# Softmax units transposed by a product with a diagonal, and another order of work in the dispatch

### What is the reference?

```python
# mixture of experts: 8 experts x 128 slots, 256 tokens
logits = einsum('bnd,esd->bnes', xn, sn)
dispatch = softmax(logits, axis=1)                    # over the tokens
combine = softmax(logits.reshape(b, n, e * s), -1)    # over the slots
slots = einsum('bnd,bnes->besd', xn, dispatch)
h = gelu(einsum('besd,edh->besh', slots, w1) + b1, approximate=False)
eo = einsum('besh,ehd->besd', h, w2) + b2
out = einsum('bmd,bnm->bnd', eo.reshape(b, e * s, d), combine)

# second cross-attention: 16 heads of 64
attn = softmax(einsum('bqhd,bkhd->bhqk', q, k) * scale, axis=-1)
out = einsum('bhqk,bkhd->bqhd', attn, v).reshape(b, n, 1024) @ w_out + b_out
```

### What was edited?

The exponentials stay as they are. GpSimd makes a diagonal matrix of the inverse sums (identity times `row_inv`, 128 x 2 x 128), and TensorE transposes and scales by a product of the exponentials with it. The diagonals lie in the fourth buffer of `ex`, so the ring has three. In the dispatch, the low parts of the keys are made sooner, the first expert's w1 product stands behind the third unit's transposes, and the later slot products, the token maximum and the spread are put in another order.

```diff
@@ -74,7 +74,7 @@
     ACT_ORDER.remove(name)
     ACT_ORDER.insert(ACT_ORDER.index(late) + 1, name)
 DVE_ORDER.remove("rT")
-DVE_ORDER.insert(DVE_ORDER.index("kp0"), "rT")
+DVE_ORDER.insert(DVE_ORDER.index("kp2"), "rT")
 DVE_ORDER.remove("zT")
 DVE_ORDER.insert(DVE_ORDER.index("vp0"), "zT")
 ORDER = list(TASKS)
@@ -123,6 +123,7 @@
     HP = H // 2
     assert N == 256 and D == 256 and S == P and HD0 == 16 and HD1 == 64 and HT == 8 and E == 8
 
+    UNITS = 3
     U_SLOT = H
     U_HEAD1 = H + PAIRS
 
@@ -228,6 +229,7 @@
         combT = sb("combT", [P, 2, 2, N], F32R)
         eo_raw = sb("eo_raw", [P, 2, D], F32)
         eo_s = sb("eo_s", [P, 2, 2, D], F32R)
+        diag = ex[:, UNITS, :, :].rearrange("p i (q s) -> p i q s", s=P)
         h = ex[:, 0:2, :, :].rearrange("p a q n -> p (a q n)").rearrange("p (h s) -> p h s", s=S)
         with nc.sbuf_tensor("v1_lo", [P, NT, HP, 3, HD1], F32R) as v1_lo:
             pass
...
@@ -372,23 +374,22 @@
             return comb[:, k:k + 2, :] if u < U_HEAD1 else halves(bank(S0 + u % 2))
 
         def pe_unit_transposes(pe, u):
-            pe.wait_ge(norm_ready, u - U_SLOT + 1)
+            pe.wait_ge(diag_ready, u - U_SLOT + 1)
             at_least(pe, prob_lo_ready, u - U_SLOT - 1)
             dst = halves(bank(T0 + u % 2))
             for k in range(2):
                 for q in range(2):
-                    last = nc.tensor.transpose(dst[:, k, q * P:q * P + P], ex[:, u % 4, q, k * P:k * P + P], ident[:, :])
+                    last = nc.tensor.matmul(dst[:, k, q * P:q * P + P], ex[:, u % UNITS, q, k * P:k * P + P], diag[:, u % 2, q, :],
+                                            start=True, stop=True)
             last.then_inc(trans_ready, 1)
 
         def act_unit_exp(act, u):
             act.wait_ge(max_ready, u + 1)
-            if u < U_HEAD1:
-                act.wait_ge(pv_done, u - 3)
-            else:
-                at_least(act, trans_ready, u - U_SLOT - 3)
-                at_least(act, inv_ready, u - U_SLOT - 3)
+            act.wait_ge(pv_done, H)
+            at_least(act, trans_ready, u - U_SLOT - 2)
+            at_least(act, inv_ready, u - U_SLOT - 3)
             for q in range(2):
-                last = nc.scalar.activation(ex[:, u % 4, q, :], unit_scores(u)[:, q, :], ACT.Exp,
+                last = nc.scalar.activation(ex[:, u % UNITS, q, :], unit_scores(u)[:, q, :], ACT.Exp,
                                             bias=neg_max[:, u % 4, q:q + 1], accum_out=row_sum[:, u % 4, q:q + 1])
             last.then_inc(exp_ready, 1)
 
@@ -408,7 +409,7 @@
 
         def dve_unit_inv(dve, u):
             dve.wait_ge(exp_ready, u + 1)
-            at_least(dve, norm_ready, u - U_SLOT - 3)
+            at_least(dve, diag_ready, u - U_SLOT - 3)
             nc.vector.reciprocal(row_inv[:, u % 4, :], row_sum[:, u % 4, :]).then_inc(inv_ready, 1)
 
         def dve_lo(dst, full, hi):
@@ -422,11 +423,12 @@
             dve.wait_ge(pv_done, max(u - 1, U_SLOT))
             dve_lo(prob_lo[:, u % 2, :, :], halves(bank(T0 + u % 2)), prob_hi[:, u % 2, :, :]).then_inc(prob_lo_ready, 1)
 
-        def pool_unit_norm(pool, u):
+        def pool_unit_diag(pool, u):
+
             pool.wait_ge(inv_ready, u - U_SLOT + 1)
-            nc.gpsimd.tensor_tensor(ex[:, u % 4, :, :], ex[:, u % 4, :, :],
-                                    row_inv[:, u % 4, :].unsqueeze(2).to_broadcast([P, 2, N]),
-                                    ALU.mult).then_inc(norm_ready, 1)
+            at_least(pool, trans_ready, u - U_SLOT - 1)
+            nc.gpsimd.tensor_tensor(diag[:, u % 2, :, :], ident[:, :].unsqueeze(1).to_broadcast([P, 2, P]),
+                                    row_inv[:, u % 4, :].unsqueeze(2).to_broadcast([P, 2, P]), ALU.mult).then_inc(diag_ready, 1)
 
 
         def dve_stats(dve, r, x):
@@ -739,10 +741,13 @@
             pe_unit_transposes(pe, U_SLOT + 1)
             pe_slot_product(pe, 0)
             pe_unit_transposes(pe, U_SLOT + 2)
+            pe_hidden(pe, 0)
+            pe_slot_product(pe, 1)
+            pe_unit_transposes(pe, U_SLOT + 3)
             pe_token_max(pe)
-            pe_slot_product(pe, 1)
+            pe_slot_product(pe, 2)
             pe_token_spread(pe)
-            pe_unit_transposes(pe, U_SLOT + 3)
+            pe_slot_product(pe, 3)
 
         def pe_token_max(pe):
 
@@ -768,23 +773,23 @@
                 last = nc.tensor.matmul(bank(Y)[:, 2 * t:2 * t + 2], comb_b[:, 0, t * P:t * P + P], ones[:, :], start=True, stop=True)
             last.then_inc(csum_ready, 1)
 
+        def pe_hidden(pe, e):
+            pe.wait_ge(ring_loaded[slot_of(e)][0], 16 * uses(e))
+            pe.wait_ge(slot_copied, e // 2 + 1)
+            if e == 0:
+                pe.wait_ge(logit_copied, 2)
+            elif e == 1:
+                pe.wait_ge(prob_lo_ready, PAIRS)
+            w1 = slot_view(slot_of(e), 0, DT)
+            for hc in range(HT):
+                if e >= 2 and hc % 4 == 0:
+                    pe.wait_ge(gelu_done, (e - 2) * HT + hc + 4)
+                b = (S0 if e % 2 == 0 else T0) + hc // 4
+                last = products(bank(b)[:, hc % 4 * S:hc % 4 * S + S],
+                                [(w1[:, c, hc * P:hc * P + P], slots[:, c, e * S:e * S + S]) for c in range(DT)])
+                last.then_inc(h_ready, 1)
+
         def pe_experts(pe):
-            def hidden(e):
-                pe.wait_ge(ring_loaded[slot_of(e)][0], 16 * uses(e))
-                pe.wait_ge(slot_copied, e // 2 + 1)
-                if e == 0:
-                    pe.wait_ge(logit_copied, 2)
-                elif e == 1:
-                    pe.wait_ge(prob_lo_ready, PAIRS)
-                w1 = slot_view(slot_of(e), 0, DT)
-                for hc in range(HT):
-                    if e >= 2 and hc % 4 == 0:
-                        pe.wait_ge(gelu_done, (e - 2) * HT + hc + 4)
-                    b = (S0 if e % 2 == 0 else T0) + hc // 4
-                    last = products(bank(b)[:, hc % 4 * S:hc % 4 * S + S],
-                                    [(w1[:, c, hc * P:hc * P + P], slots[:, c, e * S:e * S + S]) for c in range(DT)])
-                    last.then_inc(h_ready, 1)
-
             def output(e):
                 if e < 2:
                     pe.wait_ge(slot_copied, PAIRS)
@@ -818,12 +823,9 @@
                                                 stop=e == E - 1 and i == 2, skip_group_check=True)
                 last.then_inc(comb_done, 1)
 
-            hidden(0)
-            pe_slot_product(pe, 2)
-            pe_slot_product(pe, 3)
             for e in range(E):
                 if e + 1 < E:
-                    hidden(e + 1)
+                    pe_hidden(pe, e + 1)
                 output(e)
                 if e > 0:
                     combine(e - 1)
@@ -1336,7 +1338,7 @@
             for t in range(NT):
                 last = nc.vector.tensor_scalar(xr[:, t, :], xc[:, t, :], r.root[:, 0, t:t + 1], None, ALU.mult)
             last.then_inc(xr_made, 1)
-            for name in ("rT", "kp0", "kp1"):
+            for name in ("kp0", "kp1", "rT", "kp2", "kp3"):
                 dve_task_lo(dve, name)
 
             def largest(dst, a, b):
@@ -1344,7 +1346,6 @@
 
             dve_unit_max(dve, U_SLOT)
             dve_unit_max(dve, U_SLOT + 1)
-            dve_task_lo(dve, "kp2")
             dve_unit_inv(dve, U_SLOT)
             dve_unit_max(dve, U_SLOT + 2)
             dve_unit_inv(dve, U_SLOT + 1)
@@ -1352,7 +1353,6 @@
             dve_unit_max(dve, U_SLOT + 3)
             dve_unit_lo(dve, U_SLOT)
             dve_unit_inv(dve, U_SLOT + 2)
-            dve_task_lo(dve, "kp3")
             largest(comb_b[:, :, :], comb[:, 4:6, :], comb[:, 6:8, :])
             dve.wait_ge(comb_max, 2)
             largest(comb_a[:, :, :], comb_a[:, :, :], comb_b[:, :, :])
@@ -1364,6 +1364,7 @@
             nc.vector.tensor_reduce(comb_stat[:, 0, :], bank(Y)[:, 0:N].rearrange("p (t n) -> p t n", t=NT), AX.X, ALU.max,
                                     negate=True).then_inc(cmax_ready, 1)
             dve_unit_lo(dve, U_SLOT + 2)
+            dve_unit_lo(dve, U_SLOT + 3)
             dve.wait_ge(cbc_ready, 1)
             nc.vector.tensor_copy(comb_b[:, 1, :], bank(Y)[:, N:2 * N]).then_inc(spread_copied, 1)
             dve.wait_ge(spread_copied, 1)
@@ -1371,8 +1372,6 @@
             for j in range(PAIRS):
                 nc.vector.tensor_tensor(comb[:, 2 * j:2 * j + 2, :], comb[:, 2 * j:2 * j + 2, :],
                                         comb_b[:, 1, :].unsqueeze(1).to_broadcast([P, 2, N]), ALU.add).then_inc(cshifted, 1)
-                if j == 1:
-                    dve_unit_lo(dve, U_SLOT + 3)
 
         def dve_wq_lo(dve, name):
             full, hi, lo = split_of(name)
@@ -1575,10 +1574,10 @@
             pool_root_guess(pool, r_norm, 4)
             pool.wait_ge(xr_hi_made, 1)
             pool_lo(xr_lo[:, :, :], xr[:, :, :], xr_hi[:, :, :]).then_inc(xr_lo_made, 1)
-            pool_unit_norm(pool, U_SLOT)
```

(11 more changed lines are left out.)

### Where does the old version spend its time?

How to read it: one execution, slowest core, us unless ns; L and a number is a source line. 1 busy time by engine, 2 the same in 40 slices (tenths; PEclk the granted TensorE clock), 3 DMA queues, 4 the chain that set the end, 5 groups by cost and what they waited for, 6 DMA issues and landing times.

```text
span 207.7 us, 3915 instructions; the slowest of 8 cores (204.5 to 207.7 us)
## 1 busy us (share of the span) xinstructions
PE 189.4 (91%) x1382; PEld 175.1 (84%) x1382; DVE 150.1 (72%) x299; ACT 128.7 (62%) x310; POOL 83.4 (40%) x82
## 2 busy tenths in 40 slices
PE   7898899999888799999999999999598799999983
PEld 7887789998778699999999999864586798998973
DVE  0836956889655976899986976967577959764683
ACT  2335754651248769974775876884539989856081
POOL 5795091192122510057330333663826467750100
PEclk9999999999999799999999999999969999999998
DMA  6464899944191002989799999999910000000001
GB/s 140 138 218 78 158 226 368 383 202 51 60 289 58 0 3 73 301 245 224 221 259 246 312 279 246 328 242 276 265 36 2 3 0 2 3 0 0 3 0 51
DMA packets 11492, 31.08 MB, mean 150 GB/s; under 512 B 2386, under 2 KB 8082, under 8 KB 8722
## 3 DMA queue, kind: packets, MB, share of 16 engines
q1 hardware_dynamic: 8018, 26.84, 43.8%
q0 software_dynamic: 2560, 3.15, 11.3%
q10 hardware_dynamic: 896, 0.85, 1.4%
HBM read 26.38 MB, written 0.26 MB: 128 GB/s over the span
## 4 chain that ended last, share of the span: by engine, by line
PE 63%; DVE 12%; issue 8%; DMA 6%; ACT 5%; POOL 3%; SPq 2%; DVEq 0%; POOLq 0%; ACTq 0%
PE bank L500 29%; PE bank L799 8%; PE bank L613 7%; DMA k_low<-k 6%; PE bank L896 3%; PE bank L380 3%; PE bank L521 2%; DVE prob_lo L415 2%; ACT ex L391 2%; PE bank L636 2%; PE bank L817 2%; SPq L1627 2%; PE bank L582 2%; PE bank L731 2%; DVE q L415 1%
## 5 line engine op out<-in xcount | busy, mean ns | idle before, releaser
L427 POOL TENSOR_TENSOR ex<-ex,row_inv 128x512 f32<-128x512 f32 x20 | 21.3, 1069 | 22.6 <-DVE row_inv L412 22.6
L500 PE MATMUL bank<-slots_sb,ring 128*128 128x128 f32 x256 | 30.0, 275 | 0.0
L500 PEld LDWEIGHTS bank<-slots_sb,ring 128*128 128x128 f32 x256 | 29.3, 192 | 0.0
L799 PE MATMUL bank<-w_s,h_s 128*128 128x256 f32 x192 | 25.0, 286 | 0.6 <-issue 0.6
L418 POOL TENSOR_TENSOR eo_s<-eo_raw,eo_s 128x256 fp32r<-128x256 f32 x7 | 8.3, 1187 | 41.2 <-ACT eo_s L1132 41.2
L799 PEld LDWEIGHTS bank<-w_s,h_s 128*128 128x128 f32 x192 | 23.5, 191 | 0.9 <-issue 0.9
L1121 ACT ACTIVATE ex<-bank,b_sb 128x128 f32<-128x128 f32 x64 | 17.9, 386 | 3.6 <-PE bank L500 3.6
L415 DVE TENSOR_TENSOR w_s<-ring,w_s 128x1024 fp32r<-128x1024 f32 x16 | 19.5, 1217 | 0.5 <-ACT w_s L1072 0.5
L391 ACT ACTIVATE ex<-bank,neg_max 128x256 f32<-128x256 f32 x32 | 14.9, 474 | 6.4 <-DVE neg_max L406 6.1
L1072 ACT ACTIVATE w_s<-ring 128x1024 fp32r<-128x1024 f32 x16 | 16.9, 1067 | 2.3 <-PE bank L799 2.1
L406 DVE TENSOR_REDUCE neg_max<-bank 128x2 f32<-128x512 f32 x16 | 11.0, 688 | 8.5 <-PE bank L500 8.4
(11 more groups left out here) (221 smaller groups left out, 508.8 us busy)
## 6 DMA issues: line engine op xcount, KB each, us to landing
ring<-in_w SPq DMA_DIRECT2D x16, 1024.0 KB, 10.8
k_both<-k POOLq DMA_DIRECT2D x8, 256.0 KB, 9.3
k_low<-k SPq DMA_DIRECT2D x8, 256.0 KB, 8.6
kv_raw<-in_w_kv SPq DMA_DIRECT2D x2, 768.0 KB, 15.4
sT_raw<-in_slotsT SPq DMA_DIRECT2D x1, 1024.0 KB, 6.5
slot_raw<-in_slots SPq DMA_DIRECT2D x1, 1024.0 KB, 17.8
b_sb<-in_b POOLq DMA_DIRECT2D x8, 128.0 KB, 9.0
ring<-in_w_q SPq DMA_DIRECT2D x1, 1024.0 KB, 16.5
```

The lines of the kernel that those rows point to most:

```text
L427: nc.gpsimd.tensor_tensor(ex[:, u % 4, :, :], ex[:, u % 4, :, :], row_inv[:, u % 4, :].unsqueeze(2).to_broadcast([P, 2, N]), ALU.mult).the ...
L500: last = nc.tensor.matmul(dst, l, r, start=i == 0, stop=i == len(prods) - 1)
L799: last = nc.tensor.matmul(bank(O0 + e % 2)[:, 0:D], l, r, start=hc == 0 and i == 0, stop=hc == HT - 1 and i == 2)
```

### What were the times without the change?

| what | value |
|---|---|
| time, median of 3 | 209.73 us (209.26 to 228.26) |
| the profiled execution | 209.51 us, span 207.7 us on its slowest core |
| PE busy | 189.4 us, 91% of the span |
| DVE busy | 150.1 us, 72% |
| ACT busy | 128.7 us, 62% |
| POOL busy | 83.4 us, 40% |
| chain that ended last | PE 63%, DVE 12%, issue 8%, DMA 6%, ACT 5%, POOL 3% |

### What was expected?

TensorE was taken as the engine nearest its limit where the change acts twice. The forecast summed 209.73 us, 5.5 us for the heads and 2 us net for the dispatch to 217.2 us, range 212.5 to 221 us.

### What happened to the run time?

Run time went up by 5.6%.

The kernel after takes 220.95 us (median of 4, 220.0 to 222.91). Its ratio to the kernel before in the same comparison is 1.056, 95% interval 1.044 to 1.068. On 209.73 us that ratio is a loss of 11.7 us (to 221.5 us); the two medians as they stand differ by 11.2 us. The profiled execution took 221.13 us, with a span of 219.3 us against 207.7 us. (The kernel before was disturbed in two of its four executions of that comparison; they are left out of the ratio.)

A forecast was written before the change was run, and what follows sets the result against it.

The forecast's parts named there:

- 5.5 us for the heads: Heads: eight instructions per unit instead of four add 7.5 us over 16 heads; idle time absorbs about 2 us.
- the path in the dispatch: Dispatch: token spread behind w1, third slot product and VectorE's low part; exponentials, GELUs, slot copies queue; first w2 product waits.
- the 2 us that were set against it: Heads: TensorE idle time, 1.16 and 0.47 us in two ten-us stretches, absorbs about 2 us with a shorter GpSimd step.
- the engine nearest its limit: Second attention: TensorE, busy 8.84 and 9.53 of 10 us; from the first expert on it hardly stops.
- the diagonal's 1.9 us repaid: Dispatch, four slot units: 1.9 us added, about repaid by low parts in idle VectorE time, shorter GpSimd waits, w1 filling gaps.
- late spread at +2 us net: Dispatch: the later token spread starts ScalarE's exponentials some 4 us later and delays the first w2 product; +2 us net.
- the clock only as a gain: Dispatch, strongest opposite case: w1 products keep TensorE at full clock, no delay reaches the experts; 212.3 us in all.

### Why the prediction missed

The prediction was 217.2 us with a range of 212.5 to 221 us, as a sum of 5.5 us for the heads and 2 us for the dispatch. The median was 220.95 us; the ratio of 1.056 makes it 221.5 us on 209.73 us, a loss of 11.7 us against the 7.5 us that were forecast. The direction, the cost in the heads and the path in the dispatch came out as predicted. The size of the dispatch's loss did not.

**The main cause of the measured outcome.** Two losses add up. The new order alone, put on the kernel before, makes it 3.4% slower (217.07 us); the product with the diagonal alone, in the old order, makes it 2.3% slower (214.09 us); both together 5.6%. The order costs because the token spread stands behind more work on TensorE, ScalarE's queue behind it runs 5.3 us later, and the first w2 product waits 4.1 us for that queue and then runs at half the clock.

**Heads: predicted +5.5 us, measured +4.6 us.** A float32 product is two instructions where a transpose is one; that was read from the counts (256 for 128 products, 80 for 80 blocks) and came out: 160 for 80 blocks, and 0.89 us in place of about 0.45 us in each head, some 7.2 us added over 16 heads. Idle time absorbed 2.6 us of it, somewhat more than the 2 us that were set against it. With the identity put back and all else kept, the heads fell from 46.3 to 41.5 us, so the ring of three buffers has no part in it, although the page shows ScalarE idle 5.3 us for the transposes before its exponentials: it was not on the path. Nor was GpSimd's step, shorter by 0.4 us: with the identity the heads took 41.5 us with the short step and 41.6 us with the long one. The prediction called TensorE the engine nearest its limit in both stretches; in the first of them, 160 to 170 us, ScalarE was busier (9.46 against 8.84 of 10 us).

**Dispatch, the diagonal's 1.9 us repaid: it came out, but not by all of the payers named.** The doubled instructions of the four slot units were to cost 1.9 us, repaid by the keys' low parts made sooner, by shorter waits for GpSimd and by w1 products in gaps. With the diagonal kept and the old order, the first w2 product started 25.2 us behind the first slot logit (the product that opens the dispatch), as before. Neither the keys' low parts nor the w1 product had moved there, so they did not pay. What did shrink were TensorE's waits for GpSimd before the first two units' transposes, from 1.8 to 0.9 us. What took up the rest is not separated. In the new order 0.6 us of the diagonal's cost remained (30.3 us with it and 29.7 us with the identity, on cores with an undisturbed clock up to there).

**Dispatch, late spread at +2 us net: the step that failed.** The new order puts the token spread behind other work; the prediction had ScalarE's exponentials start some 4 us later for it and charged that at 2 us. The path was named rightly: w1's product, the third slot product and a low part that waits for the token maximum stand ahead of the spread, and ScalarE's exponentials, GELUs and slot copies queue behind it. The fourth unit's transposes stand ahead of it too, and were left out. In the kernel after, these four are 3.6, 1.5, 1.1 (a wait) and 0.9 us, where "some 4 us" is hardly more than the first. So the spread came 5.9 us later (80.62 against 74.72 us) and the exponentials 5.2 us (82.45 against 77.24 us). The other half of the 4 us was written off without saying what takes it up. The trace of the kernel before holds only 0.5 us between the end of the slot copies (85.0 us) and the first w2 product (85.5 us). So the first w2 product came 5.1 us later against the first slot logit.

**The term that was missing: the clock.** TensorE stood idle for 4.1 us, and the first w2 product then ran at a granted clock of 0.50, 5.49 us in place of 2.88 us. With the idle stretch filled by identity products it took 3.13 us, and the stage up to the heads 64.6 us in place of 67.3 us (medians of the cores: 64.1 and 65.8 us). The prediction spoke of the clock only as a gain, kept full by w1 products in the gaps of the dispatch, and put nothing down for it behind the wait. On the slowest core the clock between 59 and 76 us did rise from 0.90 to 1.00, but the w1 product is not what raised it. The same stretch with the new order and the identity, then with the old order and the diagonal (length, busy PE, PEld, DVE, ACT, POOL, then TensorE's clock, DMA share and GB/s):

```profile
59.00:76.00 17.00, 14.13 (x101) 13.23 (x100) 9.57 (x18) 10.55 (x31) 6.28 (x5) 0.90 0.10 33
```

```profile
59.00:76.00 17.00, 15.19 (x120) 14.25 (x121) 12.47 (x25) 11.80 (x34) 4.27 (x5) 1.00 0.07 21
```

Between the first slot logit and the spread the clock fell on 6 of the 24 cores traced with transposes against the identity (three kernels, in either order), and on none of the 40 with the diagonal (five kernels). In the kernel before that fall cost nothing at the experts: cores with and without it reached the first w2 product after 25.1 to 25.2 us. With the new order it cost 1.2 to 1.5 us there (30.9 to 31.2 us in place of 29.7 us).

The sum with the measured terms: -0.2 + 5.1 + 2.2 + 4.6 - 0.1 = 11.6 us, the difference of the spans. The 2.2 us from the first w2 product to the heads are of the slowest cores; the medians of the eight cores differ by 1.8 us.

### What carries over to other kernels?

Folding a scale into a transpose is no free fusion in float32: here the transpose was one instruction per block and the same product two. On an engine that was busy 88 to 95% of the stretch, 4.6 of the 7.2 us added were paid, while the GpSimd time saved was off the path. Before a product is moved forward to fill a gap, ask what small step comes to stand behind it: here a token spread of 0.6 us, with a queue of 8 us on ScalarE behind it that had 0.5 us to spare. And when a reorder opens a wait of some microseconds on TensorE, price the clock of what follows too.

### What did the runs show of the hardware?

The transposed blocks and the plain products of the same shape run at the same rate per instruction, 0.11 us each: four transposes take 0.44 us, eight instructions of four products 0.89 us. The Trainium skill ("TensorE: Matmul & The Clock Gate", "Terms") calls the transpose mode four times faster for FP32. For blocks of 128 columns this trace shows a factor of two, and the measurement decides.

The clock can fall after less idle time than the 4.1 us of the kernel after. With the token spread brought forward by 3.7 us, TensorE waited 2.31 us, and the stretch that followed ran at a mean clock of 0.57 on the slowest core (columns as above):

```profile
85.00:87.00 2.00, 0.01 (x1) 0.01 (x1) 1.93 (x4) 2.00 (x7) 0.00 (x0) 1.00 0.73 291
87.00:91.00 4.00, 4.00 (x21) 4.00 (x22) 2.66 (x6) 3.37 (x10) 0.00 (x0) 0.57 0.96 363
```

It did not fall each time. In the same execution all eight cores had a wait of 2.3 us; on five the clock fell behind it, and on three it stayed at 1.00. One of the three (core 7):

```profile
87.12 3.13 PE L804 MATMUL bank<-w_s,h_s 128*128 128x256 f32 x24 [2.31 <-ACT slots_sb L1064]
```

Behind the wait of 4.1 us it fell on all eight cores of the kernel after. With the first w1 product moved behind the spread, a wait of 0.56 us left it at 1.00 on all eight.
